# Host-laid inputs, query-context products in four 32-row tiles, interleaved half batches, and head scaling on GpSimd

## The edit

The host hands over x, the context (also transposed), the gate weights, the biases and the expert weights in the layouts of the tiles, and puts the output's axes back; tokens are numbered batch-innermost. On the chip the transposes of the context and of the small tensors go, ScalarE forms the first inverse square root (Ln, Exp) in place of GpSimd's power, and each expert's weights come in one DMA. The loads of the second half of x move to ScalarE's queue. The query-context products of a batch become four matmuls of 32 rows and 256 columns into four banks, with two masked copies of the queries in place of four. The exponents use one bank apart from one early half; values and exponents are issued by half batches. For the first three pairs of batches the centring and scaling of the head output move from VectorE (one fused operation a batch) to GpSimd (two operations a batch).

```diff
-            for i in range(2):
-                sp.dma_start(cs_in[:, i * half:(i + 1) * half, :],
-                             ctx[i * half:(i + 1) * half].rearrange("b s d -> s b d")).then_inc(ctx_in[i], 16)
-            for lo, rows, src in ((0, NE * MC, b1.rearrange("e (m p) -> (e m) p", p=128)),
-                                  (32, NE * MC, b2.rearrange("e (m p) -> (e m) p", p=128)),
-                                  (64, NE, b3)):
-                sp.dma_start(sm[lo:lo + rows, :], src).then_inc(s.small_in, 16)
-            sp.dma_start(ets[:, 0, :], et).then_inc(s.small_in, 16)
-
-            sp.wait_ge(s.small_in, 16 * 4)
+                rows = slice(i * half, (i + 1) * half)
+                sp.dma_start(cT[:, rows, :], ctxT[:, rows, :]).then_inc(ctxT_in[i], 16)
+            sp.dma_start(cs_in[:], ctx).then_inc(s.ctx_in, 16)
+            sp.dma_start(ets[:, 0, :], et).then_inc(s.et_in, 16)
+
+            sp.wait_ge(s.ctx_in, 16)
...
+                sp.dma_start(wraw[:, e, :], W[e]).then_inc(w_in[e], 16)
...
+            out_v, xnd_v = (d[0:T, :].rearrange("(s b) d -> s b d", b=B) for d in (out, xnd))
...
+                pair = slice(2 * j, 2 * j + 2)
+                sp.wait_ge(s.x2_done, 2 * j + 2)
+                sp.dma_start(out_v[:, pair, :], x2[:, pair, :]).then_inc(s.x2_out, 16)
+                if j < B // 2 - 1:
+                    sp.wait_ge(s.xn_done, 2 * j + 2)
                 else:
-                    sp.wait_ge(s.xn_last, b - B + 3)
-                sp.dma_start(xnd[b * S:(b + 1) * S, :], xn[:, b, :]).then_inc(s.xn_out, 16)
-
-            sp.wait_ge(s.x2_out, 16 * (B + 1))
-            sp.wait_ge(s.xn_out, 16 * (B + 1))
+                    sp.wait_ge(s.xn_last, 2)
+                sp.dma_start(xnd_v[:, pair, :], xn[:, pair, :]).then_inc(s.xn_out, 16)
...
+            def scaled(j):
+
+                pool.wait_ge(s.mv2_done, 2 * j + 2)
+                pool.wait_ge(s.lns_in, 16)
+                for i in range(2):
+                    g.tensor_scalar(hl[:, j % 2, i, :], hn[:, j % 2, i, :], mv2[:, 2 * j + i, 0:1], None, ALU.subtract)\
+                        .then_inc(s.centred_done, 1)
+                for i in range(2):
+                    pool.wait_ge(s.centred_done, 2 * j + i + 1)
+                    g.tensor_tensor(hl[:, j % 2, i, :], hl[:, j % 2, i, :], lnsb[:], ALU.mult).then_inc(s.hl_done, 1)
...
+            scaled(0)
             norm2(0)
+            scaled(1)
             norm2(1)
+            scaled(2)
             choose_rows(0)
             choose_rows(1)
             choose_rows(2)
...
-            for src, ready, dst, done in ((bank[6], s.cT_ps, cT, s.cT_done), (bank[7], s.cT_ps, cT, s.cT_done),
-                                          (bank[3], s.qT_ps, qT, s.qT_done), (bank[4], s.qT_ps, qT, s.qT_done)):
-                i = 0 if src is bank[6] or src is bank[3] else 1
-                act.wait_ge(ready, 4 * i + 4)
-                a.activation(dst[:, 4 * i:4 * i + 4, :], src[:].rearrange("p (b t) -> p b t", t=S), ACT.Copy).then_inc(done, 1)
...
+            def rsqrt1(i):
+                half = slice(4 * i, 4 * i + 4)
+                act.wait_ge(s.mv1_done, 4 * i + 4)
+                a.activation(ln1[:, half], mv1[:, half, 1], ACT.Ln, bias=epscol[:]).then_inc(s.ln1_done, 1)
+                act.wait_ge(s.ln1_done, i + 1)
+                a.activation(rs1[:, half], ln1[:, half], ACT.Exp, scale=-0.5).then_inc(s.rs1_done, 1)
+            act.wait_ge(s.const_zero, 2)
+            rsqrt1(0)
+            rsqrt1(1)
+            for i in range(2):
+                act.wait_ge(s.qT_ps, 4 * i + 4)
+                a.activation(qT[:, 4 * i:4 * i + 4, :], qT_bank[i][:].rearrange("p (b t) -> p b t", t=S), ACT.Copy)\
+                    .then_inc(s.qT_done, 1)
             act.wait_ge(s.hpick_done, 1)
-            for h in range(NH // 2):
+            for h in range(2):
...
-            for h in range(NH // 2 - 1):
-                masked_queries(h)
+            masked_queries(0)
...
-                    v.tensor_tensor(cw[:, b % 2, half * 4:half * 4 + 4, :],
-                                    qk_bank(b, half)[:].rearrange("p (h t) -> p h t", t=S),
-                                    dec[:, b % 2, half * 4:half * 4 + 4, :], ALU.mult).then_inc(s.cw_done, 1)
+                    v.tensor_tensor(cw[:, b % 2, half * 4:half * 4 + 4, :].rearrange("p (r h) t -> p r h t", h=2),
+                                    qk_banks[:, 2 * half:2 * half + 2, :].rearrange("p r (h t) -> p r h t", t=S),
+                                    dec[:, b % 2, half * 4:half * 4 + 4, :].rearrange("p (r h) t -> p r h t", h=2), ALU.mult).then_inc(s.cw_done, 1)
...
+                if j < NP - 1:
+                    return
...
             def logits(b):
 
-                pe.wait_ge(s.qm_act, 4)
+                pe.wait_ge(s.qm_act, 2)
                 if b >= 4:
-                    pe.wait_ge(s.qm_dve, 4)
-                for half in range(2):
-                    if 2 * b + half >= 3:
-                        pe.wait_ge(s.cw_done, 2 * b + half - 2)
-                    rows = slice(64 * half, 64 * half + 64)
-                    t.matmul(qk_bank(b, half)[:].rearrange("p (h t) -> p h t", t=S), cT[rows, b, :], qm[rows, :, b, :],
-                             start=True, stop=True).then_inc(s.qk_ps, 1)
-
-            def exponents(b):
-
-                if b == 0:
+                    pe.wait_ge(s.qm_dve, 2)
+                if b >= 1:
+                    pe.wait_ge(s.cw_done, 2 * b)
+                for r in range(4):
+                    rows = slice(32 * r, 32 * r + 32)
+                    last = t.matmul(bank[r][:, 0:2 * S].rearrange("p (h t) -> p h t", t=S), cT[rows, b, :], qm[rows, :, b, :],
+                                    start=True, stop=True, tile_position=(32 * r, 0))
+                    if r % 2 == 1:
+                        last.then_inc(s.qk_ps, 1)
+
+            def exponents(b, half):
+
+                if b == 0 and half == 0:
                     pe.wait_ge(s.max_in, 16 * 3)
                     pe.wait_ge(s.lt0_in, 16)
-                    pe.wait_ge(s.const_done, 6)
-                    pe.wait_ge(s.qm_dve, 4)
+                    pe.wait_ge(s.const_done, 7)
+                    pe.wait_ge(s.qm_dve, 2)
                 if b == 1:
                     pe.wait_ge(s.lt1_in, 16)
                 if b == 2:
                     pe.wait_ge(s.lt_in, 16 * (B - 2))
                 pe.wait_ge(s.rh_done, b + 1)
-                for half in range(2):
-                    if b >= 1:
-                        pe.wait_ge(s.dec_done, 2 * b + half - 1)
-                    dst = arg_bank[half][:].rearrange("p (h t) -> p h t", t=S)
-                    t.matmul(dst, LT[:, b, :], RH[:, NH * b + 4 * half:NH * b + 4 * half + 4, :], start=True, stop=False)
-                    t.matmul(dst, identb[:], negb[:].unsqueeze(1).to_broadcast([128, 4, S]), start=False, stop=True)\
-                        .then_inc(s.arg_ps, 1)
-
-            def values(b):
-                if b % 2 == 0 and b >= 4:
-                    pe.wait_ge(s.hn_done, b // 2 - 1)
-                if b == 0:
-                    pe.wait_ge(s.v1_done, 4)
-                if b == 2:
-                    pe.wait_ge(s.sx_done, 2)
-                for h in range(NH):
-                    pe.wait_ge(s.cw_done, 2 * b + h // 4 + 1)
+                if b >= 1:
+                    pe.wait_ge(s.dec_done, 1 if (b, half) == (1, 0) else 2 * b + half)
+                dst = arg_bank(b, half)[:].rearrange("p (h t) -> p h t", t=S)
+                t.matmul(dst, LT[:, b, :], RH[:, NH * b + 4 * half:NH * b + 4 * half + 4, :], start=True, stop=False)
+                t.matmul(dst, identb[:], negb[:].unsqueeze(1).to_broadcast([128, 4, S]), start=False, stop=True)\
+                    .then_inc(s.arg_ps, 1)
+
+            def values(b, half):
+                if half == 0:
+                    if b % 2 == 0 and b >= 4:
+                        pe.wait_ge(s.hn_done, b // 2 - 1)
+                    if b == 0:
+                        pe.wait_ge(s.v1_done, 4)
+                    if b == 2:
+                        pe.wait_ge(s.dec_done, 2)
+                pe.wait_ge(s.cw_done, 2 * b + half + 1)
+                for h in range(4 * half, 4 * half + 4):
                     c = (DH + 1) * (NH * (b % 2) + h)
                     first = (NH * b + h) * (DH + 1)
                     last = t.matmul(pv_bank[b // 2 % 2][:, c:c + WIDE * (DH + 1)], cw[:, b % 2, h, :],
                                     v1_rows[:, first:first + WIDE * (DH + 1)], start=True, stop=True)
-                last.then_inc(s.pv_ps, 1)
+                if half == 1:
+                    last.then_inc(s.pv_ps, 1)
...
-            for j in range(NP):
-                logits(2 * j)
-                if j == 0:
-                    keep_warm(WARM["gate scans"])
-                    scores_x()
-                    keep_warm(WARM["gate maxima"])
-                    pe.wait_ge(s.em_done, 1)
```

(154 more changed lines are left out.)

84 lines of the change are left out of this document (29 added, 55 removed).

## The program it belongs to

```
x, ctx: (8, 128, 128) f32; 8 heads of width 16; 8 experts 128 -> 512 -> 512 -> 128
q = layernorm(x); k = v = ctx
ig = [q,k,v] @ igate_w.T + igate_b;  fg = [q,k,v] @ fgate_w.T + fgate_b
log_D[s,t] = cumsum(log_sigmoid(fg))[s] - cumsum(...)[t] + ig[t]   (t <= s)
C = (q_h k_h^T / 4) * exp(log_D - max_t log_D)
h = C v_h / (max(|sum_t C|, exp(-max)) + 1e-6)
x = x + layernorm(h) * ln_scale
scores = layernorm(x) @ expert_tokens.T; top 2 of 8 experts for each token
x = x + sum over the chosen experts of 0.5 * MLP_e(layernorm(x))   (gelu, biases)
```

## The kernel as it stood

| what | before |
|---|---|
| median of three runs | 169.38 us (168.8 to 171.2) |
| the profiled execution, its own time | 169.91 us |
| its span | 168.1 us |
| granted TensorE clock, mean | 0.983 of full speed |
| TensorE busy | 151.3 us (90%) |
| VectorE, ScalarE, GpSimd busy | 123.1, 109.7, 102.9 us |
| the chain that ended last | PE 70%, POOL 13%, DVE 6% |
| HBM read, written | 14.70 MB, 2.69 MB |

### Profiler output for the unedited kernel

One profiled execution on the slowest core, in us unless ns is written; L12 is line 12 of the kernel. 1 busy time (PEld: TensorE's weight loads), 2 busy tenths in 40 slices (PEclk: granted clock), 3 DMA queues, 4 the chain that ended last, 5 costly groups with the idle time before them and its releaser, 6 DMA issues.

```text
span 168.1 us, 3182 instructions
## 1 busy us (share of the span) xinstructions
PE 151.3 (90%) x1020; PEld 127.2 (76%) x1020; DVE 123.1 (73%) x373; ACT 109.7 (65%) x242; POOL 102.9 (61%) x128
## 2 busy tenths in 40 slices
PE   7999969999999997993999999999999999999700
PEld 2496326676769746893999999999999999999600
DVE  0889569697979977999895977959869599543400
ACT  3275397465638746781987979969889698754300
POOL 7799100002149589997778868787788741838370
PEclk9999999999999999999999999999999999999985
DMA  5579402999999830000111304122132120313030
GB/s 145 136 267 374 121 13 81 352 367 367 369 364 365 242 85 13 0 0 4 31 37 21 41 21 41 31 25 21 37 31 41 21 21 0 32 11 31 8 39 6
DMA packets 19210, 17.72 MB, mean 105 GB/s; under 512 B 2136, under 2 KB 13880, under 8 KB 19192
## 3 DMA queue, kind: packets, MB, share of 16 engines
q1 hardware_dynamic: 15408, 15.21, 27.3%
q0 software_dynamic: 3392, 2.18, 11.0%
q10 hardware_dynamic: 392, 0.10, 0.3%
HBM read 14.70 MB, written 2.69 MB: 103 GB/s over the span
## 4 chain that ended last, share of the span: by engine, by line
PE 70%; POOL 13%; DVE 6%; issue 2%; ACT 2%; DMA 2%; POOLq 1%; SPq 0%; DVEq 0%
PE bank L1391 43%; PE bank L1252 9%; PE bank L1218 5%; POOL dec L446 5%; POOL ohb L444 3%; PE bank L1160 3%; PE bank L1237 3%; PE bank L1238 2%; PE bank L1448 2%; POOL out_rows L519 2%; DMA RH<-parts 2%; PE bank L1380 1%; POOL qm L438 1%; DVE qm L814 1%; POOLq L68 1%
## 5 line engine op out<-in xcount | busy, mean ns | idle before, releaser
L519 POOL DMA_INDIRECT out_rows<-ys,ids x24 | 37.7, 1572 | 19.3 <-DVE ys L1086 11.2
L1391 PE MATMUL bank<-g1h,whi 128*128 128x304 f32 x128 | 39.6, 309 | 0.0
L1391 PE MATMUL bank<-g1l,whi 128*128 128x304 f32 x128 | 38.6, 301 | 0.0
L1391 PE MATMUL bank<-g1h,wlo 128*128 128x304 f32 x128 | 38.5, 301 | 0.0
L714 ACT ACTIVATE g<-bank,smt 128x304 f32<-128x304 f32 x63 | 31.3, 520 | 10.3 <-PE bank L1391 10.3
L873 DVE TENSOR_TENSOR wlo<-wraw,whi 128x512 fp32r<-128x512 f32 x48 | 30.8, 686 | 1.8 <-ACT whi L626 1.3
L626 ACT ACTIVATE whi<-wraw 128x512 fp32r<-128x512 f32 x48 | 28.1, 653 | 1.3 <-PE bank L1316 1.3
L506 POOL DMA_INDIRECT xg<-xn_rows,ids x18 | 21.1, 1171 | 6.7 <-issue 4.6
L1391 PEld LDWEIGHTS bank<-g1h,whi 128*128 128x128 f32 x128 | 24.1, 188 | 0.3 <-issue 0.2
L1391 PEld LDWEIGHTS bank<-g1h,wlo 128*128 128x128 f32 x128 | 24.1, 188 | 0.0
L1391 PEld LDWEIGHTS bank<-g1l,whi 128*128 128x128 f32 x128 | 24.1, 188 | 0.0
(11 more groups left out here) (204 smaller groups left out, 318.9 us busy)
## 6 DMA issues: line engine op xcount, KB each, us to landing
wraw<-in_L_ffn_W SPq DMA_DIRECT2D x8, 1024.0 KB, 9.2
wraw<-in_L_ffn_W SPq DMA_DIRECT2D x16, 256.0 KB, 8.9
xs<-in_x SPq DMA_DIRECT2D x2, 256.0 KB, 3.3
cs_in<-in_ctx SPq DMA_DIRECT2D x2, 256.0 KB, 4.9
out_rows<-cs_in SPq DMA_DIRECT2D x8, 64.0 KB, 2.7
xn_rows<-qn SPq DMA_DIRECT2D x8, 64.0 KB, 2.4
out_rows<-ys,ids POOLq DMA_INDIRECT x24, 3.3
xg<-xn_rows,ids POOLq DMA_INDIRECT x18, 2.8
```

What stands on the lines that cost most here:

```text
L519: g.indirect_dma_start(out=out, out_offset=bass.IndirectOffsetOnAxis(ap=ids[0:n, col:col + 1], axis=0), in_=ys[0:n, e % 2, c, :], in_offse ...
L1391: last = t.matmul(dst, wcol(w, p, layer, k, m), act_(k), start=(n == 0), stop=(n == 3 * (1 if layer == 1 else MC) - 1))
```

## A guess before measuring

It took a serial first-stage chain and a never-idle TensorE in the loop as bounds, with GpSimd's list work setting the experts' start. 169.4 - 2.7 (first stage) - 3.4 (products) + 1.3 (GpSimd) = 164.6 us, range 161.5 to 168.0.

## On the chip

Run time went up by 4.0%.

The changed kernel takes 179.53 us (median of 10 runs, 175.5 to 179.94) against 169.33 us before (median of 10, 168.78 to 171.58). In some executions a kernel is slower with a lower mean granted clock (above 179 us at 0.946 to 0.951 of full speed for the changed kernel), and the ratio leaves those of both kernels out: 1.0404, 95% interval 1.0336 to 1.0473, slower by 4%. The profiled execution took 176.83 us, its span is 175.0 us and its mean clock 0.960 (before: 168.1 us and 0.983).

A forecast was written before the change was run, and what follows sets the result against it.

The forecast's parts named there:

- shorter query-context products: Loop on TensorE: each moving pass falls from 512 to 256 columns, saving about 0.43 us a batch, 3.4 us over eight.
- two new single buffers: Loop: single buffering of products and exponents, counted only among the causes of 0.7 us bubbles per batch in the 172 us outcome.
- The forecast's own bad case: Loop: tiles not overlapping four deep, single buffering and VectorE's wait for GpSimd add 0.7 us bubbles per batch; 172 us, chance 0.06.
- The row tiles: Query-context products on TensorE: four tiles run side by side, saving about 0.43 us a batch.
- The first stage: Serial chain to the decay rows: context copy, two query copies and earlier normalised queries give about 2.7 us off.
- The two masked copies that went: First stage on VectorE: two of three query copies ahead of the gates go, 1.38 us of 2.07 off the chain.
- The scaling of a pair: Loop on GpSimd: four new operations cost up to 3.2 us a pair; partly hidden, so 1.3 us charged.
- the forecast's sum: Whole kernel: 169.4 - 2.7 - 3.4 + 1.3 = 164.6 us; faster by over 2% at 0.65.

## Review

### Why the prediction was wrong, and what made the kernel slower

**The main cause is the place of the score products in TensorE's program.** The change issues the loop by half batches and puts the score products of a pair, which VectorE needs to choose the experts, behind the second half of the odd batch's values, with the ranks of the same pair right behind them. VectorE keeps its program's order, so it stood for 6.9 us (three waits, the longest 3.5 us) before it could choose experts and weigh the next batch; TensorE then stood for up to 1.95 us before the ranks, 3.0 us in two waits. Moving that one call ahead of the exponents of the batch's second half took the changed kernel from 179.53 us to 171.28 us (medians; fastest runs 175.5 and 168.69 us), and its span from 175.0 to 170.1 us. Putting scores and ranks as late in the kernel before, and changing nothing else, took it from 169.43 us to 178.35 us (fastest runs 168.25 and 174.45 us), with waits of 9.8 us for the scores. Two edits in opposite directions agree. The Trainium skill, on its page "PSUM — Partial Sum Buffer", section "Engine vs sequencer instructions", says that the queues of ScalarE, VectorE and GpSimd are strictly first in, first out, and that matmuls start in program order. The trace agrees: VectorE was idle for 3.47 us before the scores at 40.58 us, although the exponentials and the products of the next batch had ended at 39.05 us, and weighed them only behind the choice, at 42.15 us.

**The step that failed.** The forecast of 164.6 us took 3.4 us off for shorter query-context products, because TensorE's loop had no gap, and so credited every 0.43 us taken from a batch to the end. For the new order of the loop it charged nothing. It read that order only for its two new single buffers and did not follow the scores through it: their wait on VectorE had no row in the trace before because they came in time. That term, put at nothing, measured some 7 us (fastest runs 175.5 and 168.69 us). The forecast's own bad case, 172 us at a chance of 0.06, had VectorE waiting too, but for GpSimd's scaling and the single buffers; the link that broke was another.

**The row tiles: right in themselves, worth little to the loop.** It was expected that four tiles of 32 rows run side by side and save 0.43 us a batch. The products' share of the chain fell from 1.06 to 0.64 us, 0.42 us. But the same change splits the values in halves, and these stand in the chain with 1.98 us in place of 1.76: a plain batch went from 3.79 to 3.57 us, half of what was credited. Each tile writes a bank of its own. The Trainium skill's page "TensorEngine Tiling (Array Packing)", under "Gotcha 1: PSUM Pressure", says that different row tiles write to different banks and that this adds to the pressure on them. Here four banks hold one batch's products where three held one and a half, and the exponents are left with one. That a busy ScalarE then stops TensorE is seen in TensorE's waits for the exponentials, 2.4 us in all, where the kernel before has none listed; that the one bank is the reason was not tested.

**The first stage: 2.7 us expected, 0.3 us measured.** The two masked copies that went (1.38 us) were counted as time on the path. They had ended at 13.18 us, and the gate products on TensorE at 13.02 us (11.07 + 1.95): two paths of nearly equal length, so that the copies alone could give 0.16 us. The gates are now read at 11.91 us, 1.3 us earlier than at 13.21, since their products start earlier (9.82 us). Of that 0.3 us is left at the loop. TensorE was idle 1.9 us, for a wait that the change adds ahead of the transpose of the maxima, the clock fell to its lower level, and the twelve warming products behind it took 4.06 us in place of 2.76. That fall costs some 0.6 us: in the changed kernel with the scaling back on VectorE, whose first stage is the same, the clock stayed up in the profiled execution and the first exponents started at 21.51 us in place of 22.27, with 0.14 us of lead from before. With more warming products ahead the clock held there as well, but that kernel took 177.32 us, and its clock fell later, in the loop.

**GpSimd: right in kind, too dear.** The scaling of a pair was charged with up to 3.2 us of its time and 1.3 us at the end; it took 2.05 us. In the changed kernel undoing it brought nothing resolved (175.83 us, ratio to before 1.0396 against 1.0404), because VectorE waited for the scores anyway. With the scores early as well, undoing it moved the last row choices from 58.7 to 57.9 us and gave 168.16 us (167.36 to 168.68), ratio to before 0.9931 (0.9872 to 0.9989). That the time fell with it is not shown: the one run of the early scores alone at a like clock took 168.69 us.

**The clock, not forecast.** In the profiled execution before it stayed at full speed to 162 us. In the changed one gaps of TensorE are followed by stretches at 1.2 GHz, from 18 to 22 and from 86 to 90 us; with the second, 36 products of the experts took 6.63 us in place of 5.09. The Trainium skill's page "TensorE: Matmul & The Clock Gate", section "What's actually happening", describes a gate with these two levels that follows TensorE's recent activity; the trace agrees as far as both falls come after idle time. But not every such gap is followed by a fall, and the kernel before has a run at a mean clock of 0.958 too (172.89 us). The falls come on top of the lost time and differ from run to run: with late scores in the kernel before, the run at clock 0.987 took 174.45 us and the others, at 0.958 to 0.964, 177.85 to 179.06.

**What stays open.** With both costs undone the kernel is 0.7% faster than before, not the 3% that the forecast's sum would give. In its trace the last values end at 54.4 us (before 55.3), but the last row choices start at 57.9 us (before 58.1), so almost nothing of the first stage and the shorter products reaches them. Two batches still take 4.5 us, with ScalarE's copies ahead of the exponentials, where the kernel before took 4.43 us; moving these copies made two batches 0.4 us shorter and the one between 0.5 us longer. Whether a second bank for the exponents or a lighter ScalarE would free the gain was not tried. GpSimd's stage from the last row choices to the lists took 20.5 us in some traces (the kernel before, the changed one, the early scores alone) and 18.9 to 19.1 us in others (the scaling on VectorE, with late scores or early; the early scores with ScalarE's copies moved); what makes the difference was not looked into, and it is larger than the whole 0.7%.

### What to carry to other kernels

When a change reorders the program of one engine, list for each consumer on the other engines when its input is issued before and after, also for inputs that no wait shows today; a wait that is absent from the profile may be absent because the producer stood early enough. An operation of half a microsecond that another engine needs belongs ahead of the long work, and its consumer's answer should not be asked for directly behind it. To find such a fault, compare the engine-to-engine waits of both traces and look for a pair that is new.

### What was not expected of the hardware

- The same gap is not always followed by the same clock. An idle time of TensorE of 1.9 us before 18.04 us was followed by the lower level in the changed kernel, one of 1.79 us at the same place, with the scaling back on VectorE, by full speed. A gap of 1.95 us in the loop (before 42.49 us) was followed by full speed in the changed kernel, and by the lower level with the late scores in the kernel before (before 42.39 us). One of 2.81 us ahead of the lists (before 78.67 us) was followed by full speed in the kernel before, one of 2.77 us in the changed kernel by the lower level.
- Four tiles of 32 rows by 256 columns took 0.64 us in the chain where two of 64 rows by 512 took 1.06 us. If the passes themselves take half as long, these two numbers leave 0.22 us that does not shrink (an estimate from them alone).
